# Attention on eight cores: image 1's row maxima enter the transposed scores through an operand row instead of a product, with a new order of work

## What was changed

For image 0 nothing changes in how maxima are added. For image 1 two DMAs for each pair of heads copy `neg_max` from 98 partitions into row 127 of `q_aug`, against which `k_aug` holds a row of ones; the transposed product then contains the maxima and the max product of image 1 is left out. As `neg_max` holds two queries a partition, image 1's scores take every second query (`z:T:2`) for each half. Row 127 is cleared again by a DMA before layer 1. The loads of layer 1's weights are issued by the same queue behind layer 0's copies. The order of the steps on TensorE, VectorE and ScalarE is written out anew: s = scores, T = transposed scores, b = max product, V = values, r = sum, p = projection.

```diff
--- before.py
+++ after.py
@@ -51,6 +51,7 @@
 REL_ROWS = H * HC
 NF = 2 * H - 1
 AUG = 128
+MAX_ROW, ZERO_ROW = AUG - 1, AUG - 9
 STRIDE = 8
 SPREAD_Q = (4, 5, 6)
 SPREAD_REL = (0, 1, 2, 3)
@@ -76,6 +77,12 @@
         ("aug", 1): 0, ("max", 1): 6}
 
 
+ORDER = ["""s0 s1 s2 T0 T1 s3 s4 b0 b1 s5 b2 s6 b3 s7 T2 s8 b4 s9 b5 s10 T3 s11 b6 b7 V0 s12 T4 s13 b8 s14 b9 s15 T5 s16 b10 s17 b11
+            s18 s19 s20 V1 s21 s22 s23 T6 T7 V2 T8 r0 T9 V3 T10 p0 T11 V4 p1 V5 r1""",
+         """s0 s1 s2 T0 T1 s3 s4 b0 b1 s5 b2 s6 b3 s7 T2 s8 b4 s9 b5 s10 T3 s11 b6 b7 s12 T4 s13 b8 s14 b9 s15 T5 s16 b10 s17 b11
+            s18 V0 s19 s20 s21 V1 s22 s23 T6 T7 V2 T8 p0 T9 V3 T10 p1 T11 V4 p2 V5"""]
+
+
 def attention_steps(layer):
 
 
@@ -84,27 +91,17 @@
 
 
 
-    heads = G * NH
-    steps = [("scores", 0, 0), ("scores", 0, 1), ("scoresT", 0, 0), ("scores", 0, 2)]
-    for n in range(G * PAIRS):
-        i, p = divmod(n, PAIRS)
-        for m in range(2):
-            steps += [("bias", i, 2 * p + m)]
-            if 2 * n + 3 + m < heads:
-                steps += [("scores", *divmod(2 * n + 3 + m, NH))]
-        if n < G * PAIRS - 1:
-            steps += [("scoresT", *divmod(n + 1, PAIRS))]
-        else:
-            steps += [("project", 0, 0), ("project", 0, 1)] if layer else [("sum", 0, 0), ("sum", 1, 0), ("project", 0, 0)]
-        if n >= 2 and n % 2 == 0:
-            steps += [("values", *divmod(n // 2 - 1, QUADS))]
-    steps += [("values", 1, 2)]
+    names = {"s": ("scores", NH), "T": ("scoresT", PAIRS), "b": ("bias", NH), "V": ("values", QUADS), "p": ("project", QUADS), "r": ("sum", 1)}
+    steps = []
+    for step in ORDER[layer].split():
+        product, per_image = names[step[0]]
+        steps += [(product, *divmod(int(step[1:]), per_image))]
     if layer == 0:
-        steps += [("project", 0, 1), ("project", 0, 2), ("project", 1, 0), ("mean", 0, 0), ("project", 1, 1), ("var", 0, 0),
+        steps += [("project", 0, 2), ("project", 1, 0), ("mean", 0, 0), ("project", 1, 1), ("var", 0, 0),
                   ("project", 1, 2), ("early", 0, 0), ("early", 1, 0), ("mean", 1, 0), ("early", 0, 1), ("var", 1, 0),
                   ("early", 1, 1), ("biases", 0, 0)]
     else:
-        steps += [("project", 0, 2)] + [("project", 1, q) for q in range(QUADS)]
+        steps += [("project", 1, q) for q in range(QUADS)]
     return steps
 
 
@@ -265,6 +262,8 @@
                                                             sem("ln_ready"))
         w_v_ready, v_ready, rstd_ready, ln_var_ready, eps_set, log_ready = sem("w_v_ready"), sem("v_ready"), sem("rstd_ready"), sem("ln_var_ready"), sem("eps_set"), sem("log_ready")
         dve_step, passed = sem("dve_step"), sem("passed")
+        max_loaded = [sem(f"max_loaded{p}") for p in range(PAIRS)]
+        max_rows_cleared = sem("max_rows_cleared")
 
         def tile_c(quad):
             return bank_c[:, 0, 0:T]
@@ -436,15 +435,27 @@
                 load_rel(0, 0, i)
                 load_rel(0, 1, i)
 
+            def load_max(layer, p):
+
+                for m in range(2):
+                    a_wait_done(sp, ("scores", layer, 1, 2 * p + m))
+                    sp.dma_start(q_aug[MAX_ROW:MAX_ROW + 1, p, 1, m].bitcast(F32),
+                                 neg_max[:, 1, 2 * p + m].bitcast(F32)).then_inc(max_loaded[p], 16)
+
             sp.wait_ge(aug_loaded[1], 16 * MOVES)
+            for p in range(PAIRS):
+                load_max(0, p)
             for dst, src in conv_loads:
                 sp.dma_start(dst, src).then_inc(conv_loaded, 16)
             for t in range(3):
                 rows = slice(t * HD, (t + 1) * HD)
                 sp.dma_start(conv_w[:, rows], a["conv_w"][:, rows]).then_inc(conv_w_loaded[t], 16)
+
+            b_wait_done(sp, ("scoresT", 0, G - 1, PAIRS - 1))
+            sp.dma_start(q_aug[MAX_ROW:MAX_ROW + 1, :, 1].bitcast(F32), q_aug[ZERO_ROW:ZERO_ROW + 1, :, 1].bitcast(F32)
+                         ).then_inc(max_rows_cleared, 16)
             sp.wait_ge(q_high_ready, 3)
             take_wait()
-            b_wait_done(sp, ("scoresT", 0, G - 1, PAIRS - 1))
             load_q_high(1, 0)
             load_q_low(1, 0)
             load_rel(1, 0, 0)
@@ -457,6 +468,8 @@
             load_k_high(1, 1)
             load_k_low(1, 1)
             load_rel(1, 1, 1)
+            for p in range(PAIRS):
+                load_max(1, p)
             for i in range(G):
                 for z in range(2):
                     y_wait(sp, i, z, False)
@@ -520,10 +533,12 @@
                 a_wait_free(pe, use)
                 if i == 1 and n == 0:
                     pe.wait_ge(aug_loaded[1], 16 * MOVES * (layer + 1))
+                    if layer:
+                        pe.wait_ge(max_rows_cleared, 16)
                 if i == 0 and n == 0 and layer:
                     pe.wait_ge(centred_ready, 6)
                 for z in range(2):
-                    ins = mm(tile_a(use)[0:HALF, z * T:(z + 1) * T], q_aug[:, n // 2, i, n % 2, z * HALF:(z + 1) * HALF],
+                    ins = mm(tile_a(use)[0:HALF, z * T:(z + 1) * T], q_aug[:, n // 2, i, n % 2, z:T:2] if i else q_aug[:, n // 2, i, n % 2, z * HALF:(z + 1) * HALF],
                              k_aug[:, n // 2, i, n % 2, :], start=True, stop=True)
                 ins.then_inc(a_full_of(use), 1)
 
@@ -532,10 +547,14 @@
 
                 use = ("scoresT", layer, i, p)
                 b_wait_free(pe, use)
+                if i:
+                    pe.wait_ge(max_loaded[p], 32 * (layer + 1))
                 for m in range(2):
                     for z in range(2):
-                        mm(tile_b(use)[0:HALF, m, z * T:(z + 1) * T], k_aug[:, p, i, m, z * HALF:(z + 1) * HALF],
-                           q_aug[:, p, i, m, :], start=(z == 0), stop=False, skip_group_check=True)
+                        ins = mm(tile_b(use)[0:HALF, m, z * T:(z + 1) * T], k_aug[:, p, i, m, z * HALF:(z + 1) * HALF],
+                                 q_aug[:, p, i, m, :], start=(z == 0), stop=(i == 1 and z == 1), skip_group_check=True)
+                if i:
+                    ins.then_inc(b_full_of(use), 1)
 
             def add_max(layer, i, n):
 
@@ -918,10 +937,10 @@
                     dve.wait_ge(sums_padded, 1)
                 for n in range(G * PAIRS):
                     maxima(layer, *divmod(n, PAIRS))
-                    if n >= 4 and n % 2 == 0:
-                        normalise(layer, *divmod(n // 2 - 2, QUADS))
-                normalise(layer, 1, 1)
-                normalise(layer, 1, 2)
+                    if n == G * PAIRS - 2:
+                        normalise(layer, 0, 0)
+                for quad in range(1, G * QUADS):
+                    normalise(layer, *divmod(quad, QUADS))
                 if layer == 0:
                     for i in range(G):
                         statistics(1, i)
@@ -1095,7 +1114,7 @@
                     softmax(layer, *divmod(n, PAIRS))
                     if layer and n == 0:
                         ln_rstds(2)
-                    if n >= 2 and n % 2 == 0:
+                    if n >= 3 and n % 2:
                         take_attn(layer, *divmod(n // 2 - 1, QUADS))
                 take_attn(layer, G - 1, QUADS - 1)
                 if layer == 0:
@@ -1342,6 +1361,8 @@
         first = STRIDE * REL_FIRST + SPREAD_REL[n]
         key_rows[first:first + STRIDE * (H - 1) + 1:STRIDE] = one_hot
 
+    key_rows[MAX_ROW] = 1
+
     taps = np.stack([arr(f"L1_conv_w_pool_{n}").reshape(3, 3, HD) for n in "qkv"], 2).reshape(3, 3, TR)
     conv_block = np.zeros((3, W, W, TR), np.float32)
     for i, j, mw in np.ndindex(3, 3, W):
```

## The program it belongs to

```python
# layer 0, for each image and head (layer 1: q, k, v = layer_norm(dwconv3x3(.)), output o + q before the projection)
attn = jnp.einsum('bqd,bkd->bqk', q * scale, k)
rel_h = jnp.einsum('bhwc,hkc->bhwk', r_q, Rh)
rel_w = jnp.einsum('bhwc,wkc->bhwk', r_q, Rw)
attn = (attn.reshape(b * nh, h, w, h, w) + rel_h[:, :, :, :, None] + rel_w[:, :, :, None, :]).reshape(b * nh, h * w, h * w)
attn = jax.nn.softmax(attn, axis=-1)
out = jnp.einsum('bqk,bkd->bqd', attn, v)
...
x = x + _L0_conv_ref(_gn(x), ...)
x = x + _L1_conv_ref(_gn(x), ...)
```

## The kernel as it stood

| | |
|---|---|
| time, median of 3 runs | 111.42 us (111.35 to 111.44) |
| profiled execution, its own time | 111.66 us |
| its span, slowest core (core 4) | 109.5 us (cores 107.8 to 109.5), granted clock 1.000 |
| busy: PE / weight load / VectorE / ScalarE / GpSimd | 100.8 / 85.3 / 71.5 / 55.9 / 23.5 us |
| layer 0: first scores; values of the last four heads start; their sums are transposed (L903) | 24.54; 45.39; 46.71 us |
| layer 0: issue of the first and last load for layer 1 (L441, L444) | 31.82; 32.56 us, the second for three transfers |
| TensorE busy from 32 to 40 us and from 90 to 96 us | 8.00 of 8.00, 6.00 of 6.00 us |
| a maximum on VectorE (L892) | 550 ns, two in a row 1.00 us |
| last VectorE instruction starts | 106.10 us |

### Its profile

The page is one execution under the profiler, slowest core; times in us unless marked ns, Lnnn a source line. Parts: engine busy times, 40 slices in busy tenths (PEclk is TensorE's granted clock), DMA queues, the critical chain, the costliest instruction groups (busy, mean ns, idle before and its releaser), DMA issues.

```text
span 109.5 us, 2416 instructions; the slowest of 8 cores (107.8 to 109.5 us)
## 1 busy us (share of the span) xinstructions
PE 100.8 (92%) x936; PEld 85.3 (78%) x938; DVE 71.5 (65%) x193; ACT 55.9 (51%) x100; POOL 23.5 (21%) x34
## 2 busy tenths in 40 slices
PE   5998999969999999997999999999979979999980
PEld 2574499959898888776989997998969868888760
DVE  5878924678878998275250569088909685998480
ACT  7238485752675656223323066879634764657400
POOL 8990090000010222220000000305080720222200
PEclk9999999999999999999999999999999999999999
DMA  2797025658628988000000000053586510000003
GB/s 45 189 219 214 7 78 147 180 176 233 168 72 242 239 270 259 29 3 0 0 0 6 0 0 0 13 155 99 164 238 181 153 54 0 3 6 0 0 0 110
DMA packets 6950, 10.82 MB, mean 99 GB/s; under 512 B 843, under 2 KB 6109, under 8 KB 6940
## 3 DMA queue, kind: packets, MB, share of 16 engines
q1 hardware_dynamic: 6940, 10.68, 35.0%
HBM read 4.66 MB, written 0.30 MB: 45 GB/s over the span
## 4 chain that ended last, share of the span: by engine, by line
PE 61%; DVE 11%; ACT 7%; SPq 7%; issue 6%; DMA 4%; POOL 1%; DVEq 0%
PE bank_b L548 7%; SPq L398 7%; PE bank_c L569 7%; PE bank_b L537 6%; PE bank_b L512 5%; PE bank_b L475 4%; PE bank_a L526 4%; DMA q_aug<-rel 4%; PE bank_b L704 3%; PE bank_a L590 3%; PE bank_a L704 3%; PE bank_b L725 3%; ACT ln_sq L1154 2%; PE bank_c L526 2%; PE bank_a L580 2%
## 5 line engine op out<-in xcount | busy, mean ns | idle before, releaser
L1090 ACT ACTIVATE probs<-bank_b 98x784 f32<-98x784 f32 x24 | 19.8, 825 | 10.6 <-PE bank_b L548 10.6
L892 DVE TENSOR_REDUCE neg_max<-bank_a 98x2 fp32r<-98x392 f32 x32 | 16.9, 550 | 3.7 <-PE bank_a L526 3.6
L548 PE MATMUL bank_b<-ident_r,neg_max 98*98 98x196 f32 x96 | 17.5, 267 | 0.0
L1257 POOL TENSOR_TENSOR attn<-attn,sums 128x196 f32<-128x196 f32 x11 | 6.7, 606 | 41.2 <-DVE sums L910 41.2
L548 PEld LDWEIGHTS bank_b<-ident_r,neg_max 98*98 98x98 f32 x96 | 12.0, 164 | 3.5 <-issue 2.8
L537 PE MATMUL bank_b<-q_aug,k_aug 128*98 128x196 f32 x96 | 12.7, 255 | 0.0
L526 PE MATMUL bank_a<-k_aug,q_aug 128*98 128x196 f32 x64 | 11.0, 256 | 0.6 <-issue 0.6
L892 DVE TENSOR_REDUCE neg_max<-bank_c 98x2 fp32r<-98x392 f32 x16 | 8.8, 552 | 4.2 <-PE bank_c L526 4.1
L569 PE MATMUL bank_c<-probs,v_aug 128*32 128x196 f32 x192 | 10.5, 335 | 0.0
L537 PEld LDWEIGHTS bank_b<-q_aug,k_aug 128*98 128x98 f32 x96 | 10.5, 163 | 0.0
L512 PE MATMUL bank_b<-full,rel_w 128*84 128x56 f32 x112 | 10.0, 257 | 0.0
(11 more groups left out here) (130 smaller groups left out, 181.0 us busy)
## 6 DMA issues: line engine op xcount, KB each, us to landing
conv_w<-in_conv_w SPq DMA_DIRECT2D x3, 771.8 KB
q_aug<-rel SPq DMA_DIRECT2D x16, 128.6 KB
q_aug<-high SPq DMA_DIRECT2D x8, 147.0 KB
k_aug<-high SPq DMA_DIRECT2D x8, 147.0 KB
q_aug<-low SPq DMA_DIRECT2D x4, 147.0 KB
k_aug<-low SPq DMA_DIRECT2D x4, 147.0 KB
w_qkv<-in_w_qkv SPq DMA_DIRECT2D x1, 432.0 KB
w_o_all<-in_w_o SPq DMA_DIRECT2D x1, 384.0 KB
```

Of the source, the lines that this page charges most:

```text
L548: ins = mm(dst[:, :, z * HALF:(z + 1) * HALF], neg_max[:, i, n, z:z + 1].to_broadcast([HALF, HALF]), ident_r[:].unsqueeze(1).to_broadcast( ...
L892: v.tensor_reduce(neg_max[:, i, 2 * p + m], tile_a(use)[0:HALF, 0:2 * T].rearrange("p (z t) -> p z t", z=2), AX_X, ALU.max, negate=True).t ...
L1090: s.activation(probs[0:HALF, pair % PROBS].rearrange("p m z t -> p m (z t)"), tile_b(use)[0:HALF, :, 0:2 * T], ACT.Exp).then_inc(b_done_of ...
L1257: v.tensor_tensor(attn[:, i, q, 0:T], attn[:, i, q, 0:T], sums[:, q, 0:T], ALU.mult).then_inc(attn_ready, 1)
```

## Measured

The kernel now needs 1.8% more time.

The changed kernel takes 113.34 us (median of 4 runs, 112.9 to 113.75) against 111.38 us (4 runs, 111.04 to 111.44): a ratio of 1.018, 95% interval 1.014 to 1.023. The profiled execution took 112.9 us, with a span of 110.9 us on its slowest core (110.1 to 110.9). Forecast were 108.8 us and 107.6 to 110.5. Some executions are a per cent or two slower than others of the same kernel and are left out of the ratios, so a ratio can differ by some tenths of a per cent from that of the medians beside it.

What follows compares the result with a forecast made beforehand. The prediction took TensorE's work to set attention's pace, with image 1's operand landings fixed. Gains of 1.9 us in layer 0 and 0.9 in layer 1, 2.8 us, less 0.2 for a copy wait, gave 108.8 us, range 107.6 to 110.5.

Steps and rivals of the forecast that it cites:

- 0.2 us for them: Image 1's last transposed pairs: 0.2 us taken off the gain for a wait on the copies.
- the last maximum: VectorE's last maximum of image 1, forecast near 38.9 us in layer 0 and 98 us in layer 1.
- the last pair: Image 1's last transposed pair, forecast to come up near 41.5 us in layer 0 and 99.9 us in layer 1.
- the way to the slower side: DMA queue: copies take 4 us or more and queue, every transposed pair of image 1 waits; 112.5 us; slower 0.09.
- TensorE's work sets the pace: Attention: TensorE is almost never idle, so taking work off it shortens the time; 2.8 us over both layers.
- the 4.6 us of the max products: Image 1 on TensorE: leaving out 12 heads' max products at 0.19 us each removes 2.3 us a layer.
- 1.8 us that the prediction charged for the new order: Attention, image 1: waiting for operands and work moved behind their landing take back 0.4 us in layer 0, 1.4 in layer 1.
- 12.1 us of work: Layer 0: TensorE's work behind image 1's first scores, from about 31.9 us; last values to end near 44.2 us.
- The landing of image 1's operands: Moments the change does not move: operands landed by 31.82 us in layer 0 and 89.66 us in layer 1.
- The later issue of layer 1's weights: Convolution weights issued behind the copies, near 39 us instead of 32.56, landing near 52 us, ahead of their use.
- The room for a copy's latency: Between image 1's last maximum and last transposed pair: 2 to 2.6 us left for a copy out of 98 partitions.

## Review

### Why the prediction was wrong

The forecast was 2.6 us less; measured were 2.0 us more.

**The cause of the slower time: the pace of the copies.** The 12 copies of a layer leave one DMA queue one behind the other, 0.76 us of work and 0.80 us from one to the next, so a pair of heads can start its transposed scores only every 1.6 us, and in layer 0 the last one starts 12.1 us behind image 1's first scores instead of 10.3 without copies (medians of the cores). With the copies and the wait for them left out (the maxima of image 1 then enter nowhere) the kernel took 0.988 of the time before instead of 1.018, and the stretches of image 1 in the two layers, from its first scores to the start of the last values, were 1.74 and 1.41 us shorter. With one copy a pair in place of two it took 0.985, and those stretches were the same as without any. So the copies cost 3.2 us by their number and nothing by the latency of one. The prediction took off 0.2 us for them. It compared the last maximum (38.9 us; on the slowest core it ended at 39.9) with the last pair (41.5 us) and asked whether one copy fits between; it does, at 2.05 us from the maximum to the landing. It never multiplied 12 copies by the time that the queue needs for one. The trace of the kernel before had rows for an estimate: 0.59 to 0.84 us on the queue for each operand move. It named copies queueing behind one another as the way to the slower side, at 112.5 us, and gave it 0.09; for that it asked for copies of 4 us or more, and 0.8 us each was enough.

**TensorE does not set the pace of image 1 alone.** The step was that TensorE's work sets the pace, so the 4.6 us of the max products come back whole, less 1.8 us that the prediction charged for the new order (0.4 us in layer 0, 1.4 us in layer 1): 2.8 us to gain. With the new order, no products and no copies the stretches of image 1 gave 0.8 us. The runs price the two terms in either sequence. With the products left out and the old order kept, the stretches shortened by 1.23 and 1.14 us, 2.4 us, and the time was 0.972; the new order then adds 0.30 and 1.29 us, 1.6 us, about what was charged. With the new order put in first and the products kept, the stretches grow by 3.6 us and the time was 1.040 (1.1 to 1.7 us of it by a lower granted clock on the slowest core); leaving the products out then gives 4.4 us, nearly the whole 4.6. So it can't be said which of the two terms was mis-sized, only that together they were too good by 2.0 us, because something beside TensorE holds the stretch. The traces point to VectorE. TensorE's busy share of 11.00 of 11 us hid that VectorE, with 9.96 of 11 us, had only 1 us a layer to give: maxima and the transposes of the sums take 9.5 us of that stretch and do not shrink, and with the products left out of the old order the chain of waits runs over VectorE from 35.03 to 44.33 us. In the new order the burst of scores stands in the same line: the changed kernel has 5.3 us from the first scores of image 1 to its first transposed pair in layer 0, for 4.5 us of work. No run made VectorE's work smaller, so this part is read and not shown.

The terms together, in the two stretches of image 1: products left out in the old order -2.4 us, the new order without them +1.6, the copies +3.2; in sum +2.4. The time rose by 2.0 us. Attention began 0.4 us sooner in the changed kernel's profiled execution, and in layer 1 image 1's first scores came 0.2 us sooner behind image 0's, neither of which an experiment explains.

The prediction's own sum has a slip: 12.1 us of work behind 31.9 us end at 44.0 us and not at 44.2, which is 2.2 us less than before in layer 0 and not 1.9. With it the forecast would have been 108.5 us; it changes nothing of the above.

**What was right.** The landing of image 1's operands was as forecast: in layer 0 its first scores start 7.34 us after image 0's, before and after. The later issue of layer 1's weights is free: they were issued from 43 us on instead of 32, and the first convolution starts 13.13 us behind the start of layer 0's last values in both kernels. It was closer than forecast: on the slowest core the last convolution weights landed at 57.6 us, not near 52, and that convolution starts at 59.65 us. Weights that take every second query cost nothing, 0.18 us for a head's scores as before. The room for a copy's latency, 2 to 2.6 us, was also well placed: the old order with the copies in it shows 2.05 us. In that kernel nothing hides it, and it took 1.38 of the time before.

The latency of one copy is near what the Trainium skill gives as the fixed time of a DMA that GpSimd issues, about 2.0 us (DMA: Bandwidth & Descriptors, Anatomy of one DMA); these copies are issued by SyncE, and it was 2.04 to 2.06 us from the maximum to the landing. The same page of the Trainium skill says that starting DMAs from several engines at once "will only save the time on the sequencer it takes to initiate the DMA, which is usually small relative to the DMA itself" (Issuing engines are not separate DMA queues). The first half agrees with what was seen when ScalarE issued half of the copies: each copy kept its 0.76 to 0.77 us (median) on its queue, and layer 0's pairs waited no more. The second half doesn't hold for these copies: 0.76 of 2.05 us is more than a third, and it was the part that could not overlap on one queue.

### What to carry to other kernels

A small DMA has two prices: the time from issue to landing, which an earlier start can hide, and the time on the issuing queue, which adds up; before moving work to a queue, multiply its count by the second and compare with the stretch in which the results are wanted (12 x 0.8 = 9.6 us here, for 12 maxima that came within 7.2 us). Before a gain is taken from the engine that looks full, look at the next one in the same stretch: VectorE's 9.96 of 11 us named the size of the gain, 1 us and not 2.3. And price an order of work by itself when a change needs it: here it took back 1.6 us of the 2.4 us that the products were worth in the old order.

### What the runs showed of the hardware

- A copy of 98 partitions with 8 bytes each into one row, 784 bytes, holds the queue for 0.76 us (24 copies, 757 to 783 ns), more than an operand move of 147 KB on the same queue (0.59 us). Its bytes don't set the time.
- Two queues worked at the same time with hardly any loss (medians 761 and 772 ns a copy, against 758 on one queue alone; the longest 1,215 ns), but ScalarE, which issued among its other work, started nothing else meanwhile: three copies took it 2.40 us, for 1.64 us of which it computed nothing.
- In the kernel that waited for each copy the granted clock of TensorE fell to 0.53 in a stretch of 25 us in which it was busy for 11.16 us; from the start of a transposed pair to the next product it was 0.75 us there and 0.42 us at full clock, and the values took 1.47 us and 0.80.
- With the products in the new order, TensorE waited 1.39 to 1.82 us for operands in layer 1; on three of 8 cores the granted clock fell to 0.50 for 3.4 us behind it, and the stretch took 16.60 us instead of 15.09. The five others waited too and kept their clock.
